# An attention and expert tower: turnings of the gates later, half steps in one float32 matmul, value rows ahead of scores

## The diff under test

The turning of the gates (PE step 3) moves from slot 21.5 to 22 for batch 0, and for batches 1, 2 and 3 from expert steps 7, 23 and 39.5 to 11, 27 and 43; other steps of the same batches move too. Batch 1's gate softmax takes its exponential from a tanh on ACT and four small DVE operations, as batches 2 and 3 did already. A half step for keys or queries was two matmuls with a high and a low part in `float32r` on 128 rows; it is one `float32` matmul on the 64 rows of one half, so the subtraction that made the low part of the rows and the split of the weights are gone. In slots 6, 9 and 12 two half steps stand, one in front of the scores of that slot and one behind. The values of batches 2 and 3 move from slots 10 and 13 to 13 and 19, and all value rows in the slot stand in front of the scores, on PE and on DVE.

```diff
-        hS = sb("hS", [128, 2, NP], F32R)
+        hS = sb("hS", [128, 2, NP])
...
-        PE_POST = by_slot((15, 15.5, 16, 21.5), (22, 22.5, 23) + x(7), x(7.5, 11, 11.5, 23), x(27.5, 31, 31.5, 39.5))
-        ACT_POST = by_slot((15, 16, 18, 22), (22, 23) + x(0, 7), x(8, 11, 15, 23), x(28, 31, 35, 40))
+        PE_POST = by_slot((15, 15.5, 16, 22), (22.5, 23) + x(3, 11), x(11.5, 15, 15.5, 27), x(31, 31.5, 35, 43))
+        ACT_POST = by_slot((15, 16, 18, 22), (23,) + x(0, 5, 11), x(12, 15, 19, 27), x(31, 32, 37, 43))
...
-                           (15,) * 3 + (19,) + (20,) * 4 + (22,) + x(0) * 8 + x(2) * 9,
-                           (22,) * 3 + x(1) * 5 + x(4) + x(14) * 8 + x(16) * 3 + x(18) * 4 + x(20) * 2,
-                           x(8) * 3 + x(22) * 5 + x(26) + x(34) * 9 + x(36) * 4 + x(38) * 4)
-        POOL_POST = by_slot((9, 12), (15, 20), (22,) + x(2), x(15, 23))
+                           (15,) * 3 + (19,) + (20,) * 4 + (22,) + x(4) * 9 + x(6) * 8,
+                           (22,) * 3 + x(2) * 5 + x(10) + x(18) * 8 + x(20) * 4 + x(24) * 3 + x(26) * 2,
+                           x(8) * 3 + x(22) * 5 + x(28) + x(36) * 4 + x(38) * 6 + x(40) * 3 + x(42) * 4)
+        POOL_POST = by_slot((9, 12), (15, 20), (22,) + x(3), x(15, 23))
...
-        HALVES = {6: (0,), 7: (1,), 8: (2, 3), 9: (4, 5), 10: (6,), 11: (7, 8), 12: (9,), 13: (10,), 14: (11,)}
-        VALUES = {4: 1, 10: 2, 13: 3}
+        HALVES = {6: (0, 1), 7: (2,), 8: (3,), 9: (4, 5), 10: (6,), 11: (7,), 12: (8, 9), 13: (10,), 14: (11,)}
+        VALUES = {4: 1, 13: 2, 19: 3}
...
-        GELU = 2
+        GELU = 1
...
# DVE
-            def weights_split():
...
-                if kind == 0:
-                    dve.wait_ge(half_h, high_copies(u))
-                    ins = nc.vector.tensor_tensor(hS[C:128, b - 2, c], ps[C:128, 7, 0:HALF], f32(hS[C:128, b - 2, c]),
-                                                  ALU.subtract)
...
+                if n in VALUES:
+                    values_biased(VALUES[n])
+                for u in HALVES.get(n, ())[:-1]:
+                    half_split(u)
                 if n + 2 < B * NT:
                     scores(n + 2)
...
# ACT
+                for b, part in ACT_POST.get(n, ()):
+                    post(b, part)
                 if n == B * NT - 1:
                     sums_out(NG - 2)
-                for b, part in ACT_POST.get(n, ()):
-                    post(b, part)
...
# PE, value_rows
-                    pe.wait_ge(half_l, low_copies(6 * (b - 2) + 1))
-                    pe.wait_ge(o_read, b)
+                    pe.wait_ge(half_h, high_copies(6 * (b - 2) + 1))
+                    pe.wait_ge(o_read, 2 * b - 1)
...
-                        x, w = f32(hS[:, b - 2, tile]), wvp[:, :]
+                        x, w = hS[0:C, b - 2, tile], wvp[0:C, :]
...
# PE, half_step
-                    n, x = 2 - kind, hS[:, b - 2, HALF * h:HALF * h + HALF]
-                    ins = split_mm(ps[:, 7, 0:HALF], [(wqk_h[:, n, :], x), (wqk_l[:, n, :], x)])
+                    rows = slice(C * h, C * h + C)
+                    ins = mm(ps[:, 7, 0:HALF], wqk[rows, 2 - kind, :, :].rearrange("p d c -> p (d c)"),
+                             hS[rows, b - 2, HALF * h:HALF * h + HALF], start=True, stop=True)
...
# PE, values
-                    pe.wait_ge(v_ev, (2, 2, 3, 4, 4, 4, 4, 4)[g])
+                    pe.wait_ge(v_ev, (2, 2, 2, 3, 3, 4, 4, 4)[g])
...
# PE, the loop over slots
+                if n in VALUES:
+                    value_rows(VALUES[n])
+                for u in HALVES.get(n, ())[:-1]:
+                    half_step(u)
                 if n + 2 < B * NT:
                     scores(n + 2)
...
-                if n in VALUES:
-                    value_rows(VALUES[n])
-                for u in HALVES.get(n, ())[:1]:
-                    half_step(u)
+                for u in HALVES.get(n, ())[-1:]:
+                    if n % GT:
+                        half_step(u)
...
-                for u in HALVES.get(n, ())[1:]:
-                    half_step(u)
+                for u in HALVES.get(n, ())[-1:]:
+                    if n % GT == 0:
+                        half_step(u)
```

More of the change, by code:

```diff
@@ L94, in audio_tower @@
         wqk = sb("wqk", [128, 2, 2, C])
-        wqk_h, wqk_l = sb("wqk_h", [128, 2, 2 * C], F32R), sb("wqk_l", [128, 2, 2 * C], F32R)
         bvc, tvc = sb("bvc", [C, 1]), sb("tvc", [C, 1])
@@ L250, in low_copies @@
         def low_copies(u):
-            return 4 * (u // 6) + (min(u % 6 + 1, 2) if u % 6 < 4 else u % 6 - 1)
+            return 2 * (u // 6) + max(u % 6 - 3, 0)
         def tanhs_until(k, r):
@@ L641, in half_split @@
                 c = slice(HALF * h, HALF * h + HALF)
-                if kind == 0:
-                    dve.wait_ge(half_h, high_copies(u))
-                    ins = nc.vector.tensor_tensor(hS[C:128, b - 2, c], ps[C:128, 7, 0:HALF], f32(hS[C:128, b - 2, c]),
-                                                  ALU.subtract)
-                if kind == 1:
+                if kind < 2:
                     return
[L648 to L651, removed]
+                dve.wait_ge(half_mm, u + 1)
+                nc.vector.tensor_scalar(qS[b][:, c], ps[:, 7, 0:HALF], qkc[:, 0:1], None, ALU.add).then_inc(half_l, 1)
             queries()
@@ L818, in _ @@
                     first_moments(2, 1, 2, 3, 4)
-                if n in VALUES:
-                    values_biased(VALUES[n])
-                if n == 4:
-                    weights_split()
                 if n == 5:
@@ L826, in _ @@
                     first_moments(3, 1, 2, 3, 4)
-                for u in HALVES.get(n, ()):
+                for u in HALVES.get(n, ())[-1:]:
                     half_split(u)
@@ L1049, in _ @@
             mm, tp = nc.tensor.matmul, nc.tensor.transpose
[L1051 to L1055, removed]
             def keys_queries(j):
@@ L1216, in half_step @@
                     pe.wait_ge(q_out, 2)
-                    pe.wait_ge(prep_dve, 9)
                 if u > 0:
-                    pe.wait_ge(*((half_h, high_copies(u - 1)) if (u - 1) % 6 in (2, 3) else (half_l, low_copies(u - 1))))
+                    pe.wait_ge(*((half_h, high_copies(u - 1)) if (u - 1) % 6 < 4 else (half_l, low_copies(u - 1))))
                 if kind == 0:
```

## The program it belongs to

```python
def reference(x, ...):
    h = _L0_tok_ref(x, W_qry, W_key, v, b)                      # windowed, (4, 742, 64)
    h = h + _L0_attn_ref(_layernorm(h), ...)
    h = h + _L0_ffn_ref(_layernorm(h), gate_w, gate_b, W1, b1, W2, b2)

def _L0_attn_ref(x, ...):
    h = _layernorm(x, ln1_g, ln1_b)
    q, k, v = jnp.split(h @ qkv_w + qkv_b, 3, axis=-1)
    attn = jnp.einsum('bnc,bmc->bnm', q, k) + rel_bias
    attn = jax.nn.softmax(attn, axis=-1) * scale
    out = jnp.einsum('bnm,bmc->bnc', attn, v) @ proj_w + proj_b
    return _layernorm(out, ln2_g, ln2_b)

def _L0_ffn_ref(xf, ...):
    probs = jax.nn.softmax(xf @ gate_w + gate_b, axis=-1)
    top2_vals, top2_idx = jax.lax.top_k(probs, 2)
    cw = jnp.zeros((N, 8)).at[jnp.arange(N)[:, None], top2_idx].add(top2_vals)
    for w1, bb1, w2, bb2, we in experts:
        acc = acc + we[:, None] * (jax.nn.gelu(xf @ w1 + bb1, approximate=False) @ w2 + bb2)
```

## Baseline

| | before |
|---|---|
| time, median of 3 runs | 195.19 us (193.04 to 196.86) |
| the profiled execution, its own time | 193.1 us |
| the profiled execution, its span | 191.3 us |
| PE busy | 171.5 us, 90% |
| DVE busy | 133.5 us, 70% |
| ACT busy | 111.8 us, 58% |
| POOL busy | 60.7 us, 32% |
| PE's share of the chain that ended last | 62% |
| DVE's share of that chain | 22% |
| ACT's share of that chain | 7% |

### Its profile

The page is one execution under the profiler, slowest core; times in us unless marked ns, Lnnn a source line. Parts: engine busy times, 40 slices in busy tenths (PEclk is TensorE's granted clock), DMA queues, the critical chain, the costliest instruction groups (busy, mean ns, idle before and its releaser), DMA issues.

```text
span 191.3 us, 3677 instructions
## 1 busy us (share of the span) xinstructions
PE 171.5 (90%) x1252; PEld 97.2 (51%) x1252; DVE 133.5 (70%) x408; ACT 111.8 (58%) x231; POOL 60.7 (32%) x82
## 2 busy tenths in 40 slices
PE   6999899879989799898999996798995999899994
PEld 6644268448857354544556443543642355344444
DVE  4299697668577773686695898189599847944660
ACT  0478657256375696658576886295564455576540
POOL 4000001202500608725307112720773443345230
PEclk9999999999999999999999999999998899999999
DMA  4316139500000000000000000961940259039501
GB/s 108 88 33 139 19 39 206 68 3 0 2 0 3 0 0 3 2 3 2 0 3 0 0 5 7 206 118 17 224 92 0 43 133 198 0 88 215 107 14 29
DMA packets 17042, 10.60 MB, mean 55 GB/s; under 512 B 11394, under 2 KB 16642, under 8 KB 17024
## 3 DMA queue, kind: packets, MB, share of 16 engines
q1 hardware_dynamic: 16416, 10.31, 26.9%
q10 hardware_dynamic: 608, 0.06, 0.2%
HBM read 9.51 MB, written 0.86 MB: 54 GB/s over the span
## 4 chain that ended last, share of the span: by engine, by line
PE 62%; DVE 22%; issue 8%; ACT 7%; POOL 0%; DVEq 0%; POOLq 0%; ACTq 0%
PE ps L1381 10%; PE ps L1373 8%; PE ps L1098 5%; PE ps L1266 5%; PE ps L1294 4%; DVE ts L690 3%; PE ps L1280 3%; PE ps L1063 3%; PE ps L1150 3%; PE ps L1328 3%; PE ps L1153 2%; PE ps L1232 2%; PE ps L1320 2%; PE ps L1209 2%; PE ps L1054 1%
## 5 line engine op out<-in xcount | busy, mean ns | idle before, releaser
L1041 ACT ACTIVATE ts<-ps,b1s 128x378 f32<-128x378 f32 (+1 forms) x64 | 31.9, 570 | 18.1 <-PE ps L1373 18.1
L690 DVE CUSTOM_DVE_ANT_0 ts<-ps,hankel 126x742 f32<-126x742 f32 x24 | 22.2, 929 | 12.6 <-PE ps L1266 12.0
L980 ACT ACTIVATE xT<-ts,nmax 126x742 f32<-126x742 f32 x24 | 21.9, 914 | 9.0 <-DVE nmax L690 8.9
L989 ACT ACTIVATE pT<-ps 126x384 f32<-126x384 f32 (+1 forms) x48 | 20.6, 482 | 7.7 <-PE ps L1280 7.4
L1381 PE MATMUL ps<-ts,w2s 128*64 128x378 f32 (+1 forms) x128 | 24.9, 510 | 0.0
L1373 PE MATMUL ps<-nS,w1s 64*128 64x378 f32 (+1 forms) x128 | 24.8, 497 | 0.0
L385 POOL TENSOR_TENSOR ln<-ln,half_neg 126x6 f32<-126x6 f32 x4 | 5.9, 1479 | 59.1 <-DVE ln L584 59.1
L1266 PE MATMUL ps<-kS,qk 64*126 64x372 f32 x96 | 20.6, 501 | 0.5 <-DVE qk L650 0.3
L1294 PE MATMUL ps<-pT,vals 126*64 126x378 f32 x96 | 18.6, 496 | 1.9 <-DVE vals L627 1.9
L1280 PEld LDWEIGHTS ps<-ident,xT 62*126 62x126 f32 (+1 forms) x288 | 11.8, 138 | 10.0 <-issue 6.5
L356 DVE TENSOR_TENSOR ts<-qbuf,kbuf 128x765 f32<-128x765 f32 x18 | 16.0, 948 | 1.0 <-ACT kbuf L894 1.0
(11 more groups left out here) (179 smaller groups left out, 302.2 us busy)
## 6 DMA issues: line engine op xcount, KB each, us to landing
gb<-gate_rows SPq DMA_DIRECT2D x8, 378.0 KB, 6.1
qk<-gate_rows SPq DMA_DIRECT2D x8, 378.0 KB, 6.3
xT<-in_x_columns SPq DMA_DIRECT2D x2, 375.0 KB, 3.9
hankel<-table_ext SPq DMA_DIRECT2D x1, 675.3 KB
xr<-in_x SPq DMA_DIRECT2D x4, 157.5 KB
w1s<-in_L_ffn_W SPq DMA_DIRECT2D x2, 256.0 KB
out<-h SPq DMA_DIRECT2D x3, 157.5 KB
w2s<-in_L_ffn_W SPq DMA_DIRECT2D x1, 256.0 KB
```

The costliest lines, as they stand in the source:

```text
L690: nc.vector.tensor_tensor_reduce(out=sc[:, i % 2, :].rearrange("p (h m) -> p h m", h=2), in0=s, in1=bias, scale=-1.0, scalar=BIG, op0=ALU. ...
L980: nc.scalar.activation(pr[:, i % 2, 0:NW], sc[:, i % 2, :], ACT.Exp, bias=nmax[:, i % 2:i % 2 + 1], scale=-1.0, accum_out=rsum[:, i:i + 1] ...
L989: nc.scalar.activation(pT[:, g % 2, :, t, q], ps[0:P, 4 + h, 0:NT * w].rearrange("p (m n) -> p m n", n=w), ACT.Copy).then_inc(pT_ev, 1)
L1041: nc.scalar.activation(ge[:, k % RG, 0:w], ps[:, k % 4, 0:w], ACT.Gelu, bias=b1s[:, k % E:k % E + 1]).then_inc(gelu_done, 1)
```

## Forecast, written ahead of the run

PE was taken to bound the kernel, busy for 171.5 of 191.3 us, the rest mostly waits for single inputs. Gains summed to 9.1 us, less a fifth for waits that only move: 7.3 us, giving 187.9 us (183.5 to 192.8).

## On the chip

Slower: a run takes 2.8% more time than it did.

The changed kernel takes 199.93 us (199.24 to 201.43), the kernel before 195.5 us in the same comparison: a ratio of 1.028, with a 95% interval of 1.015 to 1.041: slower beyond the noise, though not surely by over 2%. The profiled execution took 199.24 us, its span is 197.4 us. TensorE (PE) is busy for 174.0 us (88%, before 90%), VectorE (DVE) for 132.5 us (67%).

The account below looks back on a forecast made before the run.

Parts of the forecast that it names:

- four expert steps more before each turning: Gate turnings of batches 1 to 3: the steps give DVE some 2.8 us; 3.6 of 4.8 us of PE waits go.
- not at its limit there: Batch 1's gate softmax: the tanh adds about 1 us on DVE, which was taken not to be at its limit.
- The clock: Behind the 2.1 us wait PE's clock fell to 0.87 on the mean; without that wait 1.2 us come back.
- value rows ahead of the scores: Attention: the value rows' copy gets the time of the scores, so the product with the values gains 1.4 us.
- 1.4 for half steps: Eight key and query half steps on PE go from 0.54 to about 0.36 us each, gaining 1.4 us.
- 0.5 for their waits: Key and query half steps: some 0.5 us of waits for the DVE subtraction go.
- The logits of batch 1: Logits behind the first up products: of a 1.2 us wait for a copy by ACT, 1.0 us goes.
- The slower case that the forecast named: Value rows and half steps ahead of the scores delay maximum, exponential and turn some 4 us; gates' waits only move: 199 us.

## Afterwards

### Why the prediction was wrong

The forecast was 187.9 us, 4% faster; the kernel became 2.8% slower (1.5 to 4.1%).

**The main cause of the loss is the later slots of the gate steps.** With them alone the kernel took 202.56 us against 194.84 us (a ratio of 1.040); with everything but them it took 192.35 us (0.987). Moving batch 3's gate alone, on top of the other edits, took the ratio from 0.987 to 1.023, so that one move brings most of the loss, though its longer waits are only 3.9 us of some 7 us, and in that run's trace the clock fell already ahead of the moved steps. TensorE stood 3.1 and 3.7 us in front of the turnings of batches 2 and 3, where it had stood 2.1 and 0.8 us, and behind both its clock fell.

**The step that failed: "four expert steps more before each turning" as time given to VectorE.** The forecast counted the turnings of batches 1 to 3 as four steps later and took 3.6 of 4.8 us of waits as gone. But the logits, which begin the gate, moved as well: batch 1's from slot 23 to expert step 3, batch 2's from step 11.5 to 15.5, batch 3's from 31.5 to 35, with the turnings from 7 to 11, from 23 to 27 and from 39.5 to 43. The distances stayed 8, 11.5 and 8 steps. What did change is what VectorE does in between, in the order of the program. Its large operations there are gated products, which read a down product of the experts from PSUM and multiply it with its gate, and sums of rows. For batch 3 four gated products and two sums of rows stand behind the logits where there had been two gated products, and the first of the four stands in front of the gate and waits for down products that TensorE now makes behind the logits. From the end of the logits to the end of the gate it became 10.2 us where it was 7.0 us, while TensorE had about as much other work as before, 6.6 against 6.4 us. The difference is the wait. In batch 3's gate the logits ended at 161.3 us, and the first operation that reads them started at 162.7 us, behind a gated product that had waited until 162.2 us. The Trainium skill says the same of VectorE's queue (PSUM — Partial Sum Buffer, Engine vs sequencer instructions): it is strict FIFO. The trace agrees: no operation of the gate passes a gated product that waits.

Of the four waits, the one that the forecast had left out, batch 0's 1.1 us, did go with its half slot, and so did batch 1's 0.7 us; batches 2 and 3 more than took that back. The case that the forecast had in mind, later turnings with the logits left where they were, was not run.

**It is more than order.** With the last gate operations of batches 2 and 3 put ahead of later products on VectorE, the kernel took 196.58 us, some 3.4 us of the loss back. But batch 2's wait only moved, from 3.1 us before its turning to 2.8 us before a down product. In the 7.0 us around that wait VectorE was busy for 6.45 us and TensorE for 4.20 us. Batch 3's turning still waited 2.1 us, and its gate still began behind a gated product.

**A new wait that the forecast did not see:** 2.7 us in front of the ninth up product. The forecast set nothing against batch 1's tanh, as VectorE was "not at its limit there". That up product waits until the last output of attention has been read from PSUM, which VectorE does behind batch 1's gate; that gate has some 1.2 us more in it, the four operations after the tanh. With the reading put first, the wait went and others of 1.3, 1.1 and 1.2 us came behind it: from the last product with the values to batch 2's logits it was 16.0 us in place of 16.1 us. Added to the kernel with the gate operations earlier, the change was not faster (198.41 against 196.58 us). So taking this wait away gains nothing by itself; VectorE's results came late whichever was asked for first.

**The clock: the sign was wrong.** The forecast gave back 1.2 us, since the wait that had brought half the clock would go. The waits grew, and the trace after has two such stretches where before there was one: eight instructions took 2.73 us in place of 1.47 us. With the down products beside them that is about 1.6 us each.

The sum over the expert steps: 1.3 us of logits that came in from the attention part, 8.0 us of waits (11.7 against 3.6), about 1.7 us of clock; 11.0 of the 11.2 us by which the two traces differ there (75.3 against 64.1 us from the last product with the values to the end).

**The attention part was right in kind, not in each size.** The forecast had 3.3 us (1.4 for value rows ahead of the scores, 1.4 for half steps, 0.5 for their waits); with these edits alone the kernel gained 2.5 us. The wait for the value rows' copy went, from 1.9 us to none; their slots moved too, so the order ahead of the scores was not shown by itself to be the reason. The half steps brought nothing on TensorE: 0.63 us for one float32 matmul on 64 rows, where the forecast priced 0.36 us, against 0.54 to 0.62 us for the two matmuls before. The price had been read from up products that follow each other on alternating halves of the rows; a half step stands alone. That the alternating is the reason was not tried.

**The logits of batch 1 went as forecast:** their wait was 1.1 us and is gone, where 1.0 us had been counted. (The forecast called them the first logits; batch 0's come earlier and waited 0.2 us in both kernels.)

The slower case that the forecast named, 199 us (it gave 0.06 to anything slower by over 2%), came close in time by luck, with half its reason: the gates' waits did not go away. That value rows and half steps would hold back the scores did not happen; attention became faster.

### What to carry to other kernels

A later slot gives an engine more time only if what starts the work stays where it is; count the work between start and use on the engine that does it, in its own order, and set it against the work that the waiting engine has in the same stretch. A few small operations on an in-order queue inherit every wait of the operations in front of them, so look at which product of the waiting engine they depend on and whether it comes before or behind the start. And the price of one matmul is to be read from one that stands in like company, not from a dense row of others.

### What was not expected of the hardware

- Half the clock does not follow every wait of that length. Behind 2.1 us before one turning in the kernel before, and behind 3.1 and 3.7 us in the changed one, eight instructions took 2.7 to 2.8 us. With the last gate operations earlier in VectorE's order, a wait of 2.7 us was followed by half clock and waits of 2.8 and 2.1 us later were not. In front of the ninth up product the same 2.74 us were followed by full clock in the changed kernel (1.49 us for eight instructions) and by half clock in that other one (2.73 us). A wait's price in clock can't be read off its length alone.
- Small operations of VectorE stood still while GpSimd (POOL) worked. POOL of the kernel after (start us, us):

```profile
162.85 0.96 POOL L453 TENSOR_TENSOR kbuf<-kbuf 128x364 f32<-128x364 f32 x1 [3.42 <-DVE kbuf L829]
165.13 0.83 POOL L453 TENSOR_TENSOR kbuf<-kbuf 128x364 f32<-128x364 f32 x1 [1.32 <-DVE kbuf L829]
```

The subtraction at 163.22 us (0.65 us) and the comparison at 165.19 us (0.83 us), both with two inputs in SBUF, took 0.21 us where POOL stood idle and ended within 0.1 us of POOL's operation; the maximum with one input at 162.99 us ran in 0.20 us within the first of them. The Trainium skill (SBUF — State Buffer, SBUF: two separate sides) calls the port pair that the two engines share an exclusive lock, held for the whole instruction, which a VectorE operation with two SBUF inputs has to wait for; for these operations the trace agrees. But an operation with one input, at 169.20 us, also took 0.40 us in place of 0.19 us until POOL's operation from 168.70 us ended, so the count of inputs does not tell it all. The kernel before had such stretches too (1.04 us in place of 0.21 us at 139.89 us). In batch 3's gate they cost 1.3 us after and 0.6 us before, so they are a small part of the 3.2 us by which it grew.
